# VectorE takes part of the adapter-choice copies, diagonal blocks first, low halves behind u, other PSUM banks

### Which function is being tuned?

```python
q = _rms_norm(_layernorm(x), q_norm_w); k = _rms_norm(ctx, k_norm_w); v = ctx
q = q * cos + _rotate_half(q) * sin
k = k * cos + _rotate_half(k) * sin
scores = jnp.where(causal, jnp.einsum('bgnqd,bgkd->bgnqk', qg, k) * scale, -1e30)
out = jnp.einsum('bgnqk,bgkd->bgnqd', jax.nn.softmax(scores, axis=-1), v)
x = x + jnp.tanh(g_xattn[0]) * (out @ w_out.T)

y = _layernorm(x)
vecs = jnp.einsum('arh,bsh->bsar', A, y)
_, idx = jax.lax.top_k(jnp.linalg.norm(vecs, axis=-1), 4)
routes = jax.nn.one_hot(idx, 64).sum(-2) / 4
v = jnp.einsum('bsa,bsar->bsr', routes, vecs)
delta = jnp.einsum('bsa,ajr,bsr->bsj', routes, B, v)
x = x + jnp.tanh(g_ffn[0]) * (y @ W.T + bias + delta)
```

### What was edited?

Four things. `chosenT` and the first two of the four `spread` blocks are copied out of PSUM by VectorE and no longer by ScalarE. The transposed scores of the second query tile are made with its four diagonal key blocks first, then the four others. The low halves of the next k and q are computed behind `u_hi` and `v_lo` on VectorE, no longer between the steps of the quotients. And the banks: the transposed norms take the upper half of the bank of `ssq`, three empty places stand in `UNITS`, and `proj` comes ahead of `yT`.

```diff
@@ -48,14 +48,15 @@
     u = []
     for v in range(4):
         u += [("A", "scores", 4 * v + k) for k in range(4)] + [("F", "vecs", v)]
-    u += [("A", "maxT", 0), ("F", "ssq", 0), ("F", "normT", 0)]
+    u += [("A", "maxT", 0), ("F", "ssq", 0)]
     u += [("A", "st", n) for n in range(4)]
     u += [("F", "maskT", 0)] + [("A", "st", n) for n in range(4, 6)]
     u += [("F", "spread", v) for v in range(4)] + [("A", "st", n) for n in range(6, 12)]
     u += [("A", "pv", 0), ("A", "pv", 1), ("N", "qkT", 0), ("N", "qkT", 1), ("N", "qkT", 2)]
     u += [("A", "pv", 2), ("A", "pv", 3), ("F", "vsum", 0)]
 
-    u += [("A", "yT", 0), ("A", "yT", 1), ("A", "proj", 0), ("A", "proj", 1)]
+    u += [("-", "none", n) for n in range(3)]
+    u += [("A", "proj", 0), ("A", "proj", 1), ("A", "yT", 0), ("A", "yT", 1)]
     return u
 
 
@@ -195,9 +196,9 @@
             maskT_done=1, spread_done=4, pv_done=4, vsum_done=1, qkT_done=3, proj_done=2, acc_done=2,
 
             yT_hi_ready=2, vecs_ready=4, squared=4, ssqT_ready=1, minus_ready=1, exp_done=12, chosenT_ready=1,
-            spread_ready=4, o_hi_ready=2, v_hi_ready=1, q_hi_ready=2, k_hi_ready=1,
-
-            yT_lo_ready=2, maxed=32, norms_taken=1, routed=1, stat_step=10, q_step=8, k_step=5, q_roped=2, k_roped=1, picked=4,
+            spread_ready=2, o_hi_ready=2, v_hi_ready=1, q_hi_ready=2, k_hi_ready=1,
+
+            yT_lo_ready=2, spread_taken=2, maxed=32, norms_taken=1, routed=1, stat_step=10, q_step=8, k_step=5, q_roped=2, k_roped=1, picked=4,
             vsum_ready=1, sums_taken=2, norm_step=4, quotient_ready=2, o_lo_ready=2, v_lo_ready=1, u_hi_ready=2, q_lo_ready=2, k_lo_ready=1,
             x1_ready=2, y_step=4, rms_ready=1, var_ready=2, y_ready=2, out_ready=2, route_step=5, sum_step=2,
 
@@ -262,10 +263,10 @@
 
 
         READ = {"yT": lambda n: ("yT_lo_ready", n + 1), "scores": lambda n: ("maxed", 2 * n + 2),
-                "vecs": lambda n: ("vecs_ready", n + 1), "ssq": lambda n: ("ssqT_ready", 1),
-                "maxT": lambda n: ("minus_ready", 1), "normT": lambda n: ("norms_taken", 1),
+                "vecs": lambda n: ("vecs_ready", n + 1), "ssq": lambda n: ("norms_taken", 1),
+                "maxT": lambda n: ("minus_ready", 1),
                 "st": lambda n: ("exp_done", n + 1), "maskT": lambda n: ("chosenT_ready", 1),
-                "spread": lambda n: ("spread_ready", n + 1),
+                "spread": lambda n: ("spread_ready", n - 1) if n >= 2 else ("spread_taken", n + 1),
                 "pv": lambda n: (("sums_taken", "quotient_ready")[n % 2], n // 2 + 1),
                 "vsum": lambda n: ("v_lo_ready", 1), "qkT": lambda n: ("k_lo_ready", 1) if n == 2 else ("q_lo_ready", n + 1),
                 "proj": lambda n: ("x1_ready", n + 1)}
@@ -278,7 +279,7 @@
 
         def tile_of(u):
 
-            return (u, 0, 0) if u < KV else ((u - KV) // 2, 1 - (u - KV) % 2, 1)
+            return (u % KV, 1 if u // KV == 1 else 0, 1 if u >= KV else 0)
 
         def chain(eng, name, batch):
 
@@ -472,7 +473,7 @@
 
                 def norms_transposed():
                     wait(pe, "ssqT_ready", f)
-                    ps = take("normT", 0)
+                    ps = bank("ssq", 0)[:, SEQ:]
                     for t in range(TILES):
                         ins = nc.tensor.transpose(ps[:, t * P:(t + 1) * P], ssqT[:, t * P:(t + 1) * P], ident)
                     ins.then_inc(S["normT_done"], 1)
@@ -733,10 +734,6 @@
                 if "A" in here:
                     for u in range(4):
                         exponentials(u)
-                if "F" in here:
-                    wait(act, "maskT_done", f)
-                    nc.scalar.copy(chosenT[:, :], bank("maskT", 0)[:, :].bitcast(BF16)[:, 0:SEQ]
-                                   ).then_inc(S["chosenT_ready"], 1)
                 if here == "ANX":
                     for c in (4, 5, 6):
                         wait_split(act, c)
@@ -744,7 +741,7 @@
                     for u in range(4, 6):
                         exponentials(u)
                 if "F" in here:
-                    for v in range(4):
+                    for v in range(2, 4):
                         wait(act, "spread_done", f, v + 1)
                         nc.scalar.copy(spread[:, 2 * v:2 * v + 2, :],
                                        bank("spread", v)[:, :].rearrange("p (k t) -> p k t", k=2)
@@ -875,7 +872,7 @@
                 did, settle = chain(dve, "route_step", f)
                 wait(dve, "normT_done", f)
                 dve.tensor_copy(norms[:, :, 0:ADAPTERS].rearrange("p t (q a) -> p t q a", q=4),
-                                bank("normT", 0)[:, 0:TILES * P].rearrange("p (t q a) -> p t q a", t=TILES, q=4
+                                bank("ssq", 0)[:, SEQ:SEQ + TILES * P].rearrange("p (t q a) -> p t q a", t=TILES, q=4
                                                                           )[:, :, :, 0:RANK]
                                 ).then_inc(S["norms_taken"], 1)
                 settled_wait(dve, "norms_taken", f)
@@ -892,10 +889,17 @@
                                   -1.5, None, ALU.is_lt).then_inc(S["routed"], 1)
 
             def choose(f, add):
+                for v in range(2):
+                    wait(dve, "spread_done", f, v + 1)
+                    dve.tensor_copy(spread[:, 2 * v:2 * v + 2, :],
+                                    bank("spread", v)[:, :].rearrange("p (k t) -> p k t", k=2)
+                                    ).then_inc(S["spread_taken"], 1)
+                wait(dve, "vecs_ready", f)
                 for v in range(4):
-                    wait(dve, "spread_ready", f, v + 1)
-                    if v == 0:
-                        wait(dve, "vecs_ready", f)
+                    if v < 2:
+                        wait(dve, "spread_taken", f, v + 1)
+                    else:
+                        wait(dve, "spread_ready", f, v - 1)
                     part = vecs[:, 2 * v:2 * v + 2, :]
                     dve.tensor_tensor(part, part, spread[:, 2 * v:2 * v + 2, :], ALU.mult).then_inc(S["picked"], 1)
                 if not add:
@@ -1034,6 +1038,9 @@
                     split_lo(dve, 7)
                 if "F" in here:
                     route(f)
+                    wait(dve, "maskT_done", f)
+                    dve.tensor_copy(chosenT[:, :], bank("maskT", 0)[:, :].bitcast(BF16)[:, 0:SEQ]
+                                    ).then_inc(S["chosenT_ready"], 1)
                     choose(f, "A" in here)
                 if "A" in here:
                     inverse_sums(i, 0)
@@ -1042,15 +1049,10 @@
                     low_queries(n, 0)
                     low_queries(n, 1)
                     low_keys(n)
-                if "N" in here and "F" in here:
-                    low_keys(n)
                 if "A" in here:
                     inverse_sums(i, 1)
                     quotient_lo(i, 0)
                     quotient(i, 1)
-                if "N" in here and "F" in here:
-                    low_queries(n, 0)
-                    low_queries(n, 1)
                 if "A" in here:
                     quotient_lo(i, 1)
                 if "F" in here:
@@ -1060,6 +1062,10 @@
                     spread_v(0, u_hi, v_hi, "u_hi_ready")
                     spread_v(1, u_hi, v_hi, "u_hi_ready")
                     v_low(f)
+                    if "N" in here:
+                        low_keys(n)
+                        low_queries(n, 0)
+                        low_queries(n, 1)
                     if "A" not in here:
                         spread_low(f, 0)
                         spread_low(f, 1)
@@ -1126,7 +1132,7 @@
 
                         t, g = u // KV, u % KV
                         block_ = (probs1[:, g, 1, :] if t else probs0[:, g, :]).rearrange("p (n q) -> p n q", n=GROUP)
-                        settled_wait(pool, "exp_done", i, 5 + 2 * g if t else g + 1)
+                        settled_wait(pool, "exp_done", i, u + 1)
                         pool.affine_select(out=block_, in_=block_, compare_op=ALU.is_ge, fill=0.0, base=0,
                                            pattern=[[0, GROUP], [1, P]], channel_multiplier=-1
                                            ).then_inc(S["masked"], 1)
```

### What does the profiler show before the change?

The page is one execution under the profiler, slowest core; times in us unless marked ns, Lnnn a source line. Parts: engine busy times, 40 slices in busy tenths (PEclk is TensorE's granted clock), DMA queues, the critical chain, the costliest instruction groups (busy, mean ns, idle before and its releaser), DMA issues.

```text
span 485.9 us, 8506 instructions
## 1 busy us (share of the span) xinstructions
PE 436.7 (90%) x2678; PEld 332.2 (68%) x2678; DVE 388.2 (80%) x1129; ACT 153.1 (32%) x295; POOL 132.1 (27%) x128
## 2 busy tenths in 40 slices
PE   0246877999999999999999999999999999999997
PEld 0134247856796588848896679758885799568875
DVE  5979988869896989879996989698987974596062
ACT  0453531371026401370127202550227112710320
POOL 3474653050222223051404032222205111502100
PEclk9999897999999999999999999999999999999999
DMA  6875263011521053103511152105400351000001
GB/s 208 313 163 194 98 152 81 31 57 42 141 78 55 0 132 127 40 16 81 135 43 55 38 130 91 55 0 120 136 7 1 77 141 45 2 2 37 8 1 43
DMA packets 23445, 38.59 MB, mean 79 GB/s; under 512 B 4672, under 2 KB 11968, under 8 KB 23424
## 3 DMA queue, kind: packets, MB, share of 16 engines
q1 hardware_dynamic: 21888, 33.74, 25.2%
q10 hardware_dynamic: 1152, 4.19, 2.3%
q0 software_dynamic: 384, 0.39, 0.4%
HBM read 18.25 MB, written 4.19 MB: 46 GB/s over the span
## 4 chain that ended last, share of the span: by engine, by line
PE 48%; issue 20%; DVE 15%; POOL 8%; ACT 6%; DMA 2%; PEldq 0%; SPq 0%; PEld 0%; POOLq 0%; DVEq 0%; ACTq 0%
PE bank L416 21%; PE acc L416 13%; PE bank L442 6%; POOL probs L1130 4%; ACT probs L697 4%; POOL r_rms L1139 3%; PE bank L536 2%; PE bank L467 2%; DVE stats L801 2%; ACT spread L749 1%; DMA vecs<-in_kw 1%; PE bank L503 1%; DVE yT_lo L1082 1%; DVE roped L841 1%; DVE x_out L994 1%
## 5 line engine op out<-in xcount | busy, mean ns | idle before, releaser
L1130 POOL TENSOR_SCALAR_AFFINE_SELECT probs<-probs 128x512 f32<-128x512 f32 x64 | 53.2, 862 | 126.0 <-ACT probs L697 125.9
L869 DVE CUSTOM_DVE_ANT_0 probs<-bank,const 128x128 f32<-128x128 f32 (+1 forms) x256 | 74.1, 351 | 9.5 <-PE bank L442 8.1
L697 ACT ACTIVATE probs<-bank 128x512 f32<-128x512 f32 x96 | 50.9, 675 | 25.3 <-PE bank L503 25.3
L721 ACT ACTIVATE probs<-bank 128x512 f32<-128x512 f32 x32 | 19.1, 598 | 109.4 <-PE bank L416 109.4
L442 PE MATMUL bank<-k_stack,q_stack 96*128 96x256 f32 x256 | 42.6, 310 | 10.4 <-PEq L438 6.7
L1139 POOL TENSOR_TENSOR r_rms<-r_rms,minus_half 128x1 f32<-128x1 f32 x16 | 21.5, 1345 | 108.4 <-DVE r_rms L983 108.4
L442 PEld LDWEIGHTS bank<-k_stack,q_stack 96*128 96x128 f32 x256 | 36.9, 210 | 15.1 <-PEq L438 7.6
L416 PE MATMUL bank<-yT_hi,w_a_hi 128*128 128x256 f32 x256 | 41.6, 285 | 0.0
L416 PE MATMUL bank<-yT_hi,w_a_lo 128*128 128x256 f32 x256 | 41.1, 283 | 0.0
L416 PE MATMUL bank<-yT_lo,w_a_hi 128*128 128x256 f32 x256 | 41.0, 283 | 0.0
L787 ACT CAST yT_hi<-bank 128x512 fp32r<-128x512 f32 x16 | 9.4, 587 | 97.0 <-PE bank L427 97.0
(11 more groups left out here) (129 smaller groups left out, 837.7 us busy)
## 6 DMA issues: line engine op xcount, KB each, us to landing
q_stack<-vecs SPq DMA_DIRECT2D x96, 128.0 KB, 2.4
x_next<-in_x SPq DMA_DIRECT2D x8, 512.0 KB, 3.6
x_res<-in_x SPq DMA_DIRECT2D x8, 512.0 KB, 3.5
out<-x_out SPq DMA_DIRECT2D x16, 256.0 KB, 2.0
k_stack<-roped SPq DMA_DIRECT2D x84, 32.0 KB, 1.9
probs<-in_weights ACTq DMA_DIRECT2D x3, 512.0 KB, 8.6
ctx_next<-in_ctx SPq DMA_DIRECT2D x8, 128.0 KB, 3.4
in_yT<-in_weights ACTq DMA_DIRECT2D x2, 512.0 KB, 6.7
```

Of the source, the lines that this page charges most:

```text
L697: nc.scalar.activation(to, bank("st", u)[:, :], ACT.Exp).then_inc(S["exp_done"], 1)
L721: nc.scalar.activation(squares[:, 2 * v:2 * v + 2, :], ps, ACT.Square).then_inc(S["squared"], 1)
L869: dve.tensor_tensor_reduce(slot, ps[:, k * SEQ:k * SEQ + keys], mask[:, 2 * P - keys:2 * P], 1.0, LOWEST, ALU.add, ALU.max, maxima[:, t * ...
L1130: pool.affine_select(out=block_, in_=block_, compare_op=ALU.is_ge, fill=0.0, base=0, pattern=[[0, GROUP], [1, P]], channel_multiplier=-1). ...
```

### What were the times without the change?

| | |
|---|---|
| median of 3 runs | 487.71 us (487.17 to 487.87) |
| profiled execution | 487.68 us, span 485.9 us |
| PE busy | 436.7 us (90%) |
| DVE busy | 388.2 us (80%) |
| ACT busy | 153.1 us (32%) |
| POOL busy | 132.1 us (27%) |
| chain that ended last | PE 48%, issue 20%, DVE 15%, POOL 8%, ACT 6%, DMA 2% |

### What happened to the run time?

The kernel now needs 0.89% more time.

The changed kernel took 491.96 us (median, 491.17 to 492.46) against 487.44 us of the kernel before: ratio 1.0089, 95% interval 1.0076 to 1.0103. It is slower by 4.5 us, where 4 us faster was forecast.

A forecast was written before the change was run, and what follows sets the result against it. TensorE was taken to bound the kernel in the steady steps. Net 0.6 us in each of six full steps, some 1 us without next queries and a few tenths in the tail were summed to 4 us: 483.7 us, range 480.8 to 487.5.

The forecast's parts named there:

- step without next queries: The one step in which no next queries are made: claimed some 1 us shorter.
- tail: End of the run, whose spread copies are halved on ScalarE: claimed a few tenths of a us shorter.
- Head of the step: Score products at a step's start: their wait for yT_lo (0.45 us) and slow run (1.57 against 1.11 us) would shrink.
- the other banks: Head of a step: the first four score units no longer follow the yT banks, so about 0.9 us goes away.
- the late residual: Low halves ahead of the residual bring VectorE about 0.9 us later to y; it becomes the limit, giving back about 1.3 us.
- Middle of the step: Transposed scores and q transposes: two copies moved to VectorE end ScalarE's exponentials about 1 us earlier; TensorE gains 1.0 us.
- The sum for a middle step: Gains at head and middle less VectorE's give-back: net 0.6 us shorter in each of six full steps.
- The way to the slower side: Later residual delays y, maxima and routing on VectorE beyond the saved waits; 0.5 us a step makes 491 us; slower 0.13.

### Why was the prediction wrong?

The main cause of the slower time is that VectorE became the engine that the others wait for, at two places. The first is the wait for y. The low halves of the next q and k now stand ahead of the residual; at their old place they filled a wait for o_hi, in which VectorE now idles 0.69 us a step, and so the residual and y are late. The second is the maxima. One VectorE operation is held up about 1.9 us a step by GpSimd's bias addition, a stall that the kernel before has too, but hides. With the stall alone removed, by one more wait on GpSimd, the changed kernel took 486.63 us instead of 491.96; with the low halves alone put back 488.33 us; and with both 480.98 us, 1.3% below the kernel before (487.44 us). The same removal of the stall in the kernel before gave 0.5 us.

The copies on VectorE are a smaller cause: with them alone back on ScalarE the changed kernel took 489.52 us.

A steady step can be cut at instructions that every version has. The ends are the start of ScalarE's copy of the first yT (transposed y), the cuts between them starts on TensorE: its second group of score products, the transpose of the maxima, the first spread block, the second of the two groups that multiply the probabilities with ones and with the values ("second attend"), the projection, and the first product with u_hi. The starts were read from the timelines of one middle step; lengths in us:

| from ... to | before | changed | low halves back | no stall | both | copies back on ScalarE |
|---|---|---|---|---|---|---|
| first yT copied ... second group of scores | 8.81 | 8.86 | 7.75 | 8.87 | 7.74 | 8.71 |
| ... transposed maxima | 12.44 | 13.22 | 13.69 | 12.30 | 12.31 | 13.24 |
| ... first spread | 7.06 | 7.07 | 7.06 | 7.07 | 7.07 | 7.08 |
| ... second attend | 7.25 | 6.47 | 6.47 | 6.47 | 6.47 | 7.07 |
| ... projection | 3.92 | 4.32 | 4.47 | 4.33 | 4.46 | 3.92 |
| ... products with u_hi | 5.65 | 5.87 | 5.86 | 5.84 | 5.85 | 5.64 |
| ... next yT copied | 7.89 | 7.89 | 7.89 | 7.89 | 7.89 | 7.91 |
| whole step | 53.02 | 53.70 | 53.19 | 52.77 | 51.79 | 53.57 |

The whole profiled execution, cut at the copies of the first yT of each batch:

| | before | changed | both | copies back on ScalarE |
|---|---|---|---|---|
| up to the first full step | 72.22 | 72.03 | 71.89 | 71.51 |
| first full step | 54.16 | 53.28 | 52.35 | 53.22 |
| five more full steps | 265.25 | 268.63 | 259.17 | 268.23 |
| step without next queries | 51.52 | 52.76 | 52.00 | 52.04 |
| tail | 42.75 | 43.30 | 43.29 | 42.80 |

Point by point:

- Head of the step: the prediction took off 0.9 us for the other banks and added 1.3 us for the late residual. Together +0.4 was forecast and +0.05 measured (first row of the first table). With the low halves back this stretch is 1.1 us shorter than before: the gain was there, and the late low halves took all of it.
- Middle of the step: 1.0 us less was forecast, and 0.78 measured, right in kind. With the copies back on ScalarE 0.60 of it goes, and the remaining 0.18 stay in a kernel that still makes the diagonal blocks first.
- Not forecast: 0.62 us of that gain are given back behind it, at the projection and its products. TensorE comes earlier, but VectorE, which now makes two copies before it can pick, sum and form the quotient, does not, and TensorE waits for o_hi. With the copies back on ScalarE these two stretches are as before (3.92 and 5.64 us). In a steady step the copies give 0.60 and lose 0.63.
- Not forecast, and the step that failed: the stretch of the maxima, 0.78 us longer. The sum priced VectorE's lateness only where it delays y; in the maxima it priced nothing. Removing the stall makes this stretch 0.92 us shorter in the changed kernel, 1.4 us with the low halves back, and 0.13 us (12.44 to 12.31) in the kernel before.
- The sum for a middle step: forecast -0.6 us; measured +0.05 + 0.78 + 0.01 - 0.78 + 0.40 + 0.22 = +0.68. The five full steps behind the first lost 3.4 us together, and the first, which differs in every version, gained 0.9.
- The ends of the run had the wrong sign too. In the step without next queries about 1 us less was forecast and 1.24 us more measured; in the tail a few tenths less and 0.55 more. The tail's loss is that of the copies: with them on ScalarE it takes 42.80 us, and in all versions with them on VectorE 43.3.
- Two steps of the arithmetic do not hold by themselves. Six steps at 0.6, 1 us and a few tenths make about 4.9 us, not 4. And the 1.3 us for the late y is not worked out: 0.9 us later on VectorE, nearly 2 us earlier on TensorE and 0.7 us of slack would give about 2.1. Measured were 1.1, so that the term came out near is in part luck.
- The way to the slower side was named, with too small a chance: the late residual delays y and with it the maxima, 491 us. Its number nearly met the measured 491.96 us, but by another mechanism. With the stall removed y is as late as ever (8.87 us in the first row), and the stretch of the maxima takes 12.30 us, less than before. What makes the maxima late is the stall, which the late low halves moved to another operation.
- What the trace of the kernel before could have shown: 2.84 us for a pair of products of which the second tile's takes 0.76, so a stall of 2 us in the maxima, and few waits of VectorE for score products to hide it behind, 8.1 us in the whole run.

The Trainium skill, page "SBUF — State Buffer", section "Who interferes with whom", says that a VectorE instruction with two SBUF inputs contends with a GpSimd instruction that reads SBUF, and that one with at most one SBUF input outside the two-port modes does not. The traces agree: one product with q_sin and one with q_cos (both inputs in SBUF) took 2.50 and 2.54 us beside the addition, and the maxima, which read a PSUM bank and one SBUF mask, kept 0.28 and 0.42 us. The section also says that the issue order decides which of the two is blocked. Here the addition had begun first, by 0.41 us, and q_cos ended 0.55 us after it, as if it had waited for nearly all of it.

What stays open: the new banks were not run alone, nor the diagonal order alone, so the gain at the head is put down to the banks by the order of TensorE's waits and not by a run. Why the first full step came out shorter in all changed versions, and what besides the copies lengthens the step without next queries, was not followed up.

### What carries over to other kernels?

Where two engines are close to even, take the slack of the second one stretch by stretch before giving it work or moving its work ahead of what others need: the time won at one wait is only kept if the engine behind it also comes earlier. Read long durations as well as idle times, because a VectorE instruction that is held up by GpSimd counts as busy; compare it with the same line where GpSimd is still. A large GpSimd operation on SBUF can be held, by a wait, until VectorE works from PSUM; here that one wait was worth 5.3 us where the stall was in front of others, and 0.5 us where it was hidden.

### What did the hardware show that was not expected?

- How long GpSimd holds VectorE up depends on which VectorE operation is met and on how much of GpSimd's is left: the same 2.40 us addition cost 1.9 us to a product of two SBUF tensors that began 0.41 us into it, 0.2 us to one that began 0.30 us before its end, and nothing that can be seen to the maxima from PSUM.
- Putting the low halves back and removing the stall gave 11.0 us together (491.96 to 480.98), but 3.6 and 5.3 us alone: the waits partly hid each other.
- One wait more on GpSimd made the changed kernel 5.3 us faster, though the addition then began 8.54 us after GpSimd fell idle instead of 6.64.
